# Splitting the first group's queries and keys in two attention stages: ScalarE writes the queries' high parts, GpSimd only adds

### What does this kernel compute?

```
x   = layernorm(x + attention(x))               # ALiBi, causal     <- touched
x   = layernorm(x + masked_cross_attention(x, ctx))
x   = layernorm(x + mixture_of_experts(x))
x   = layernorm(x + state_space_block(x))
x   = layernorm(x + cross_attention(x, ctx))    # no mask           <- touched
out = layernorm(x + grouped_mixture_of_experts(x))

# an attention, 16 heads of depth 8, 128 queries, 128 or 77 keys:
q, k, v = x @ Wq + bq, src @ Wk + bk, src @ Wv + bv
y = softmax(q @ k.T / sqrt(8) [+ bias]) @ v, heads joined, @ Wo + bo
```

### What does the change do?

For the first group of both stages, ScalarE reads each query bank twice: once for `full`, and once with scale and bias multiplied by the low factors, straight into a float16 tile `high_q` (two buffers). GpSimd then only adds the two. For the keys VectorE still evicts and writes the high part (now two buffers), and adds the first two itself; GpSimd does the adds of the last two. VectorE computes the two small factor tiles at the start of the stage. The second group is as before.

```
-        high_k = s.sb("high_k", [128, N], FP16)
+        high_k = s.sb("high_k", [128, 2, N], FP16)
+        high_q = s.sb("high_q", [128, 2, N], FP16)
+        low_scale, low_bias = s.sb("low_scale", [128, 1]), s.sb("low_bias", [128, HG])
...
+        by_pool = (2, 3)
+
+        def add_first_k(engine, ops, i):
+            _, _, hg = tiles[i]
+            size, n = G * kn, split_of[i] // 2
+            engine.wait_ge(high_k_ok, n + 1)
+            ops.tensor_tensor(k[:, 0, hg].rearrange("p b t -> p (b t)"), full[:, split_of[i], 0:size], high_k[:, n % 2, 0:size],
+                              ALU.add).then_inc(first_k, 1)
...
                         ins = nc.scalar.activation(full[:, full_slot(g, i), :], bank(g, i), ACT.Identity, bias=q_bias[:, hg:hg + 1], scale=q_scale)
+                        if g == 0:
+                            if hg == 0:
+                                act.wait_ge(low_ok, 2)
+                            after(act, first_q, hg - 1)
+                            ins = nc.scalar.activation(high_q[:, hg % 2, :], bank(g, i), ACT.Identity, bias=low_bias[:, hg:hg + 1], scale=low_scale[:, 0:1])
...
-                    after(dve, first_k, n)
-                    nc.vector.tensor_scalar(high_k[:, 0:size], full[:, split_of[i], 0:size], k_low, None, ALU.mult).then_inc(high_k_ok, 1)
-                    dve.wait_ge(high_k_ok, n + 1)
-                    nc.vector.tensor_tensor(k[:, 0, hg].rearrange("p b t -> p (b t)"), full[:, split_of[i], 0:size], high_k[:, 0:size],
-                                            ALU.add).then_inc(first_k, 1)
+                    after(dve, first_k, n - 1)
+                    nc.vector.tensor_scalar(high_k[:, n % 2, 0:size], full[:, split_of[i], 0:size], k_low, None, ALU.mult).then_inc(high_k_ok, 1)
+                    if n not in by_pool:
+                        add_first_k(dve, nc.vector, i)
...
+                nc.vector.tensor_tensor(low_scale[:], q_scale, q_low, ALU.mult).then_inc(low_ok, 1)
+                dve.wait_ge(q_bias_ok, 1)
+                nc.vector.tensor_scalar(low_bias[:], q_bias[:], q_low, None, ALU.mult).then_inc(low_ok, 1)
...
+                def add_first_q(i):
+                    _, _, hg = tiles[i]
+                    wait_freed(pool, 0, i)
+                    nc.gpsimd.tensor_tensor(q[:, 0, hg, :], full[:, split_of[i], :], high_q[:, hg % 2, :], ALU.add).then_inc(first_q, 1)
...
                 for i in split_of:
                     if tiles[i][1] == "q":
-                        split_parts(0, 0, i)
+                        add_first_q(i)
+                    elif split_of[i] // 2 in by_pool:
+                        add_first_k(pool, nc.gpsimd, i)
```

More of the change, by code:

```diff
@@ L225, in attention_phase @@
         first_q, first_k, high_k_ok = s.sem("first_q"), s.sem("first_k"), s.sem("high_k_ok")
+        low_ok = s.sem("low_ok")
         high_ok = s.sem("high_ok")
@@ L623, in _ @@
             def _(pool):
+                def add_first_q(i):
+                    _, _, hg = tiles[i]
+                    wait_freed(pool, 0, i)
+                    nc.gpsimd.tensor_tensor(q[:, 0, hg, :], full[:, split_of[i], :], high_q[:, hg % 2, :], ALU.add).then_inc(first_q, 1)
                 def split_parts(g, slot, i):
                     _, kind, hg = tiles[i]
[L627 to L630, removed]
+                    n, m, total_done = SPLITS * (g - 1) + split_of[i], split_of[i] % 2, split_ok
                     size, low = (N, q_low) if kind == "q" else (G * kn, k_low)
@@ L633, in split_parts @@
                     wait_freed(pool, g, i)
-                    after(pool, total_done, n if g == 0 else n - SPLITS // 2)
+                    after(pool, total_done, n)
                     nc.gpsimd.tensor_tensor(high[:, 0:size], full[:, m, 0:size], low.to_broadcast([128, size]), ALU.mult).then_inc(high_ok, 1)
```

### Where does the old version spend its time?

One profiled execution on the slowest core, in us unless ns is written; L12 is line 12 of the kernel. 1 busy time (PEld: TensorE's weight loads), 2 busy tenths in 40 slices (PEclk: granted clock), 3 DMA queues, 4 the chain that ended last, 5 costly groups with the idle time before them and its releaser, 6 DMA issues. The chain is left out here.

```text
span 743.2 us, 12157 instructions; the slowest of 8 cores (738.1 to 743.2 us)
## 1 busy us (share of the span) xinstructions
PE 559.5 (75%) x4043; PEld 365.1 (49%) x4043; DVE 552.9 (74%) x1002; ACT 398.4 (54%) x961; POOL 393.7 (53%) x350
## 2 busy tenths in 40 slices
PE   4699965349897567677878788865765699969895
PEld 1355644225465334455556555644543456635563
DVE  3666965745787136999999999999992656957886
ACT  1476722117454458677666767655421477627552
POOL 4456422204343328879797978767732564404352
PEclk9799987659999788998899999998797799979999
DMA  7760000000000052643617070616000000000000
GB/s 177 202 185 2 2 28 7 1 0 1 1 2 1 29 168 82 206 88 142 182 46 223 8 226 20 209 21 208 0 1 18 1 1 2 4 1 1 1 16 15
DMA packets 20184, 47.02 MB, mean 63 GB/s; under 512 B 6318, under 2 KB 9471, under 8 KB 19354
## 3 DMA queue, kind: packets, MB, share of 16 engines
q1 hardware_dynamic: 20122, 46.25, 20.9%
HBM read 45.46 MB, written 0.79 MB: 62 GB/s over the span
## 5 line engine op out<-in xcount | busy, mean ns | idle before, releaser
L1908 DVE TENSOR_TENSOR_SCAN ss_state_ps<-ss_decay_ps,ss_push 128x512 f32<-128x512 f32 x128 | 150.7, 1218 | 18.3 <-ACT ss_decay_ps L1786 9.6
L2034 POOL TENSOR_TENSOR ss_push<-ss_b_all,ss_drive 128x1024 f32<-128x1024 f32 x64 | 150.5, 2354 | 21.4 <-DVE ss_drive L1506 20.7
L1786 ACT ACTIVATE ss_decay_ps<-ss_delta,ss_neg_a 128x254 f32<-128x254 f32 x256 | 107.7, 463 | 45.4 <-DVE ss_state_ps L1908 42.2
L1919 DVE TENSOR_TENSOR ss_part<-ss_state_ps,ss_c_all 128x1024 f32<-128x1024 f32 x64 | 78.4, 1225 | 2.2
L1597 PE MATMUL ss_y_ps<-ss_folded_part,w_first_ident 128*128 128x256 f32 x128 | 47.4, 456 | 39.6 <-POOL ss_folded_part L2046 39.4
L1601 PE MATMUL ss_y_ps<-ss_part,w_first_ident 128*128 128x256 f32 x256 | 75.0, 421 | 0.0
L2046 POOL TENSOR_TENSOR ss_folded_part<-ss_part 128x256 f32<-128x256 f32 x64 | 46.7, 730 | 46.5 <-DVE ss_part L1919 46.4
L1601 PEld LDWEIGHTS ss_y_ps<-ss_part,w_first_ident 128*128 128x128 f32 x256 | 55.5, 217 | 9.5
L1367 POOL TENSOR_TENSOR em_hid_low<-em_hid,em_hid_high 128x512 f16<-128x512 f32 x24 | 27.7, 1159 | 55.0 <-ACT em_hid_high L1130 54.6
L1367 POOL TENSOR_TENSOR gm_hid_low<-gm_hid,gm_hid_high 128x512 f16<-128x512 f32 x24 | 27.8, 1160 | 42.9 <-ACT gm_hid_high L1130 42.5
L1597 PEld LDWEIGHTS ss_y_ps<-ss_folded_part,w_first_ident 128*128 128x128 f32 x128 | 23.1, 213 | 55.4 <-POOL ss_folded_part L2046 51.1
(11 more groups left out here) (435 smaller groups left out, 1557.4 us busy)
## 6 DMA issues: line engine op xcount, KB each, us to landing
ss_b_all<-bc_dram SPq DMA_DIRECT2D x32, 512.0 KB, 9.9
ss_c_all<-bc_dram SPq DMA_DIRECT2D x32, 512.0 KB, 10.4
w_moe_d_gate<-d_gate SPq DMA_DIRECT2D x1, 1024.0 KB
w_moe_d_up<-d_up SPq DMA_DIRECT2D x1, 1024.0 KB
w_moe_d_down<-d_down SPq DMA_DIRECT2D x1, 1024.0 KB
w_moe_e_gate<-e_gate SPq DMA_DIRECT2D x1, 1024.0 KB, 6.2
w_moe_e_up<-e_up SPq DMA_DIRECT2D x1, 1024.0 KB, 10.7
w_moe_e_down<-e_down SPq DMA_DIRECT2D x1, 1024.0 KB, 11.0
```

The source lines that it names most:

```text
L1786: last = nc.scalar.activation(seq(decay_at(n)[:, i, :]), seq(delta[:, slot, h, :]), ACT.Exp, scale=neg_a[:, h, CH * c + i:CH * c + i + 1])
L1908: nc.vector.tensor_tensor_scan(flat(state_ps[:, n % SLOTS]), flat(decay_at(n)), flat(push_all[:, n % PUSHES]), 0.0, ALU.mult, ALU.add).the ...
L1919: nc.vector.tensor_tensor(part[:, first:first + 2], state_ps[:], rows, ALU.mult).then_inc(weighted, 1)
L2034: nc.gpsimd.tensor_tensor(push_all[:, first:first + 2], rows, drive[:, slot].unsqueeze(2).to_broadcast([128, 2, CH, N]), ALU.mult).then_in ...
```

### How fast was the old version?

| | |
|---|---|
| time, median of 3 runs | 742.86 us (742.63 to 782.63) |
| the profiled execution: its own time | 745.01 us |
| its span, slowest core | 743.2 us (cores 738.1 to 743.2) |
| PE / DVE / ACT / POOL busy | 75% / 74% / 54% / 53% |
| first attention: first projection, first scores | 11.45 us, 26.34 us |
| second attention touched: first projection of keys, first scores | 575.13 us, 589.09 us |

### What was predicted before the run?

Before the first scores, GpSimd's and VectorE's chains were taken to bound the first attention, GpSimd's alone the cross attention. Gains of 1.0 and 1.9 us, carried in full, gave 742.86 - 2.9 = 740.0 us, range 737.5 to 742.5.

### What happened to the run time?

The edit hardly moved the run time (-0.44%).

| | before | changed |
|---|---|---|
| median on one chip, 12 executions each | 745.6 us | 742.29 us (740.51 to 744.42) |
| ratio | | 0.9956, interval 0.9937 to 0.9975 |
| mean span of the 8 cores, profiled execution | 739.84 us | 736.85 us |
| start-up of the first attention, mean of 8 cores | 14.87 us | 13.70 us |
| start-up of the cross attention, mean of 8 cores | 16.33 us | 14.33 us |

A forecast was written before the change was run, and what follows sets the result against it.

The forecast's parts named there:

- GpSimd's chain: Before the first scores of both attentions: GpSimd drops four high-part passes, takes two key sums; gains 1.0 and 1.9 us.
- the reason for one wait: First attention: third key's high part comes late, VectorE's second sum still stretched to about 1.5 us beside GpSimd; adds 0.5.
- VectorE's last key and the output bias would leave the chain: First attention: both fall out of the chain releasing the scores, at about 25.3 against 26.34; 1.0 us gained.
- five sums of GpSimd one behind the other: Cross attention: from 581.8, three query sums at 1.15 and two key sums at 0.77 make 5.0 us, ending 586.8.
- 0.1 us for all waits: Cross attention: allowance for waits between engines, lowering the gain from 2.0 to 1.9 us.
- the two sums of keys were taken into GpSimd's chain: Both attentions: GpSimd takes two key sums, counted in its four sums of 1.21 us (first) and 5.0 us (cross).
- Both stages go on as one chain: After both start-ups: the summed gain is carried through in full, 742.86 - 2.9 = 740.0 us.
- The way to end slower that the forecast named: Sums on VectorE and GpSimd stretch each other; earlier scores meet a lower clock or collide with other work: 744.5 us.

### Why was the prediction right?

The change takes GpSimd's four passes over the queries' high parts out of the stretch before the first scores of two attentions; ScalarE writes these parts in 0.77 us each, in time in which it waited for projections anyway. That was forecast as a gain of 2.9 us, to 740.0 us. Measured was a ratio of 0.9956, which is 3.3 us (interval 1.9 to 4.7), and a median of 742.29 us; on the chip of that comparison the kernel before took 745.6. The time lies in the range of 737.5 to 742.5, close to its upper end, because the starting point differed from the 742.86 us of the first three executions; the gain itself was met within half a microsecond. The mechanism was right for GpSimd's chain; what VectorE and the keys' half do was misread in several places, and that the total was met so closely is in part luck.

- **The main cause.** "Start-up" is the stretch from a stage's start to its first scores, as a mean of the eight cores. With the queries' half alone, VectorE adding all keys as before, the start-ups took 13.66 and 13.41 us, against 14.87 and 16.33 before, and the mean span of the cores fell by 4.30 us in three executions; the time of the slowest core alone is too scattered to show it (ratio 0.9966, 0.9919 to 1.0014). With the keys' half alone, GpSimd still writing the queries' high parts, they grew to 16.13 and 17.85 us, and the kernel was 0.58% slower than before. The whole gain is the queries' half. It works on both engines: in the cross attention GpSimd's chain set the end before; in the first attention it was VectorE's, and that one became shorter because its sums seldom ran beside GpSimd's passes any more (at least three of its four took 1.41 to 1.53 us before; with the queries' half alone three of the four take 0.69 on every core).
- **First attention: the chain right, the reason for one wait wrong.** It was forecast that VectorE's last key and the output bias would leave the chain and that 1.0 us would be gained. GpSimd's last sum of a key releases the scores now, and the start-up fell by 1.17 us. From the eviction of the third query to the scores the forecast comes to 7.0 us (25.3 - 18.32); measured were 7.04 to 7.27 on the eight cores. How early that eviction comes differs from core to core (5.82 to 7.22 us behind the first projection), so the start-up fell by 0.4 us on one core and by 1.8 on others. That GpSimd waits for the third key's high part was forecast, at 0.5 us, and it waited 0.36. The reason given was that VectorE's second sum would still take 1.5 us beside GpSimd; it took 0.69 on all eight cores, and what was stretched instead was the second key's high part, on six of them (0.95 to 1.32 us, 0.60 on the two others), and GpSimd's own sums, which took 1.15 to 1.53 us on core 4, where the forecast had 1.21 for each.
- **Cross attention: the sum right, two of its steps wrong.** 1.9 us were forecast from five sums of GpSimd one behind the other, beginning when the second query stands; the start-up fell by 2.0 us. But the five are not one chain. After the sums of two queries GpSimd waited 1.34 us for the third key's high part, where the forecast allowed 0.1 us for all waits. That this nearly cancelled out is luck, owed to the projections: on the core that the forecast was read from, the second query was evicted 7.5 us into the stage, on seven cores of the changed kernel 6.14 to 6.40. The eighth had it at 7.55, and there the scores came 6.97 us behind it, as forecast (7.0), with a wait of 0.26 us.
- **Wrong: the two sums of keys were taken into GpSimd's chain as part of the price, and what the change would do without them was left out.** With the keys' sums of the cross attention given back to VectorE the start-up went from 14.33 to 13.30 us; the ratio was 0.9926 (0.9899 to 0.9953), against 0.9956 (0.9937 to 0.9975) for the changed kernel, which by itself does not tell the two apart. A sum takes GpSimd 0.77 us and VectorE 0.48, and on GpSimd it stands between the queries' sums and waits for VectorE.
- **Missed: VectorE's start.** The two small operations added ahead of the key bias ran into GpSimd's memset on all eight cores, and the first key was evicted 5.12 us into the stage instead of 3.86. With the memset put behind them it was 3.76 us, and the start-up still 14.4: VectorE was then held by the next operations of GpSimd. It cost nothing in this kernel; whether it costs something where VectorE's chain releases the scores was not tested.
- **"Both stages go on as one chain": borne out for the sum, not for each stage.** The start-ups fell by 3.17 us together, the mean span by 2.99, the time by 3.3. With the change in the first attention alone the mean span fell by 1.41 us for a start-up shorter by about 1.0; with the change in the cross attention alone by 1.12 us (two standard errors are 0.6) for one shorter by 1.9, and the time of the slowest core did not measurably fall (ratio 1.0003, 0.9976 to 1.0030). About 0.3 us of the difference lies behind the cross attention's first scores (154.54 us to the end against 154.21), on two cores where TensorE's granted clock stayed at 0.50 longer; where the rest went stays open.
- **The way to end slower that the forecast named, scores that find a lower granted clock: it did not take the gain.** TensorE was at 0.50 behind the first attention's first scores before and after. The stretch from there to the next stage was 80.8 us on average before and 80.4 after.

### What carries over to other kernels?

When two engines end a stage almost together, take passes off both, but weigh each move by itself: here a third engine with idle time gave the whole gain, and balancing the other two brought nothing in the first attention and cost 1 us of start-up in the cross attention. A pass taken off one engine can also shorten the chain of the other, when the two had stretched each other. A pass moved to another engine brings a handover and a place in that engine's order, and its price is the wait it meets there, not its duration alone. Where VectorE and GpSimd work side by side, an earlier start of one is worth nothing if its next operations are held until the other's have ended.

### What did the runs show of the hardware?

**A long memset of GpSimd holds VectorE's smallest operations.** In the changed kernel VectorE's key bias, 128x4 elements, took 4.63 us on all eight cores; its end at 575.51 us on core 4 is 0.04 us behind that of the memset at 575.47. In the kernel before it took 0.22 us, started 0.49 us ahead of the same memset. Two small operations more in front put it 0.23 us ahead. With the memset behind them, the operation took 0.32 us. The Trainium skill ("SBUF — State Buffer", "Who interferes with whom") describes one pair of ports that VectorE and GpSimd share, held by one instruction until it ends, with the order of issue deciding who waits, and names `tensor_scalar` among the operations that can take it. These rows agree in what is held: both held operations are `tensor_scalar`, and each ends with the memset. They do not show who came first, as the held ones have their recorded starts 0.36 and 0.23 us ahead of the long memset, while short ones ran.

**Sums of two tiles hold each other as well.** VectorE's sum of a key in the cross attention takes 0.48 us alone and 1.31 to 1.43 us when it starts while a sum of GpSimd runs; GpSimd's sum of a query goes from 1.15 to 1.48 us when the two start together. The same section of the Trainium skill ("SBUF — State Buffer", "Who interferes with whom") says that a VectorE instruction with two inputs in SBUF contends with a GpSimd instruction that reads SBUF, which these rows bear out.

**TensorE's clock falls behind the start-up, and for how long differs from core to core.** TensorE is idle for 3.6 to 3.9 us before the first scores of the first attention. Here are two cores of the same execution of the changed kernel, core 3 and then core 4 (stretch in us, its length, TensorE's busy time and matmuls, granted clock with 1.00 for 2.4 GHz, DMA share, GB/s):

```profile
26.00:28.00 2.00, 1.63 (x12) 0.80 0.85 210
28.00:30.00 2.00, 2.00 (x11) 0.50 0.80 190
30.00:32.00 2.00, 1.21 (x5) 0.85 0.42 64
32.00:34.00 2.00, 1.24 (x14) 1.00 0.39 66
```

```profile
26.00:28.00 2.00, 2.00 (x19) 0.50 0.90 220
28.00:30.00 2.00, 2.00 (x5) 0.50 0.77 191
30.00:32.00 2.00, 0.87 (x5) 0.50 0.44 46
32.00:34.00 2.00, 1.99 (x10) 0.50 0.36 65
34.00:36.00 2.00, 2.00 (x13) 0.50 0.33 74
36.00:38.00 2.00, 2.00 (x7) 0.50 1.10 192
```

Core 3 is back at 2.4 GHz before 32 us, core 4 only behind 38 us, and the stretch from the first scores to GpSimd's first operation of the next stage takes 79.18 us on the one and 82.72 on the other. The kernel before shows the same two kinds of core (about 80 and 82.7 us). The lengths are not without order: the third query was evicted 6.76 us behind the first projection on core 3 and 5.97 on core 4; on cores 0 and 5, at 6.47 and 6.38, the full clock came back 11 us behind the scores (81.21 and 81.29 us to the next stage), on cores 1, 6 and 7, at 7.09 to 7.22, after 5 us (79.41 to 79.76). Core 2, at 5.82, breaks the row with 6.5 us and 79.87. What sets the length is not shown. So a core that had its first scores 1.4 us earlier ends this stage later than its neighbour, and a gain of this size is seen in the mean of the cores before it is seen in the slowest.
